# A small softmax's exponentials: from ScalarE's Exp to powers of e on GpSimd

### What is the reference?

```python
def _L0_cond_ref(x, embedding, W0, b0, W1, b1, W2, b2, weight, bias_k):
    h = jax.nn.gelu(embedding @ W0 + b0, approximate=False)
    h = jax.nn.gelu(h @ W1 + b1, approximate=False)
    att = jax.nn.softmax((h @ W2 + b2) / T, axis=-1)
    agg_w = jnp.einsum('bk,koi->boi', att, weight[..., 0])
    agg_b = att @ bias_k
    return jnp.einsum('boi,bih->boh', agg_w, x) + agg_b[:, :, None]

x = x + _L0_ffn_ref(_L0_cond_ref(x, cond_128, ...), ...)
x = x + _L1_ffn_ref(_L1_cond_ref(x, cond_128, ...), ...)
```

### What does the change do?

The Exp of ScalarE on the logits, with its accumulated sum, goes. VectorE adds the negated maximum to the logits (`shifted`), GpSimd raises e to that power into `ex`, and VectorE sums `ex`. The buffers `euler` and `shifted` lie in `agg`, which is unused so far. ScalarE's dummy Exp on `table_probe` stays.

```diff
+        euler, shifted = agg[0:STEPS, 0:2 * MODES], agg[0:STEPS, 2 * MODES:4 * MODES]
...
+        euler_ready, shifted_ready, powers_ready, sum_ready = (sem(n) for n in ("euler_ready", "shifted_ready", "powers_ready", "sum_ready"))
...
@@ GpSimd, at the start
+            pool.memset(euler, math.e).then_inc(euler_ready, 1)
             pool.memset(ones, 1.0)
...
+            pool.wait_ge(euler_ready, 1)
+            pool.wait_ge(shifted_ready, 1)
+            pool.tensor_tensor(ex.rearrange("p a k -> p (a k)"), euler, shifted, ALU.pow).then_inc(powers_ready, 1)
             pool.wait_ge(att_copied, 1)
...
@@ ScalarE
             nc.scalar.activation(table_probe[:, :], ident[:, 0:1], ACT.Exp)
-            act.wait_ge(dve_cond, 1)
-            for a in range(2):
-                nc.scalar.activation(ex[:, a, :], logits[:, a, :], ACT.Exp, bias=nmx2[:, a:a + 1],
-                                     accum_out=sum2[:, a:a + 1]).then_inc(act_cond, 1)
...
@@ VectorE
             nc.vector.tensor_reduce(nmx2, logits, AX.X, ALU.max, negate=True).then_inc(dve_cond, 1)
+            dve.wait_ge(dve_cond, 1)
+            nc.vector.tensor_tensor(shifted.rearrange("p (a k) -> p a k", a=2), logits, bcast(nmx2, 2, MODES), ALU.add)\
+                .then_inc(shifted_ready, 1)
             nc.vector.tensor_tensor(crow.rearrange("p (a o) -> p a o", a=2),
                                     psT[0:STEPS, 0, 0:P].rearrange("p (a o) -> p a o", a=2),
                                     bcast(cbs[0:STEPS, :], 1, 2), ALU.add).then_inc(dve_cond, 1)
             nc.vector.tensor_scalar(nbthr, bthrs, -1.0, None, ALU.mult).then_inc(dve_cond, 1)
-            dve.wait_ge(act_cond, 4)
+            dve.wait_ge(powers_ready, 1)
+            nc.vector.tensor_reduce(sum2, ex, AX.X, ALU.add).then_inc(sum_ready, 1)
+            dve.wait_ge(sum_ready, 1)
             nc.vector.reciprocal(rec2, sum2).then_inc(dve_cond, 1)
```

More of the change, by code:

```diff
@@ L26 @@
 from contextlib import ExitStack
+import math
 F32 = mybir.dt.float32
```

### What did one profiled run look like?

One profiled execution on the slowest core, in us unless ns is written; L12 is line 12 of the kernel. 1 busy time (PEld: TensorE's weight loads), 2 busy tenths in 40 slices (PEclk: granted clock), 3 DMA queues, 4 the chain that ended last, 5 costly groups with the idle time before them and its releaser, 6 DMA issues.

```text
span 292.4 us, 5326 instructions; the slowest of 8 cores (288.8 to 292.4 us)
## 1 busy us (share of the span) xinstructions
PE 283.8 (97%) x1713; PEld 276.4 (95%) x1713; DVE 165.5 (57%) x522; ACT 61.1 (21%) x139; POOL 100.4 (34%) x144
## 2 busy tenths in 40 slices
PE   7989979999999999999999999999999999999995
PEld 6889969999999999999999999999999999999995
DVE  0599326775658393825376574564736538285461
ACT  3578402111302021104641001010010101001000
POOL 3159930382534374143609530110302103030300
PEclk9999979999999999999999999999999999999999
DMA  6998392545044322849571490935829277300412
GB/s 176 284 329 296 92 305 108 151 116 153 2 136 101 86 67 92 188 162 171 152 153 68 119 179 25 218 55 142 155 77 188 37 178 118 121 25 0 146 72 73
DMA packets 30187, 38.85 MB, mean 133 GB/s; under 512 B 10496, under 2 KB 21328, under 8 KB 30160
## 3 DMA queue, kind: packets, MB, share of 16 engines
q1 hardware_dynamic: 29872, 38.04, 49.9%
q10 hardware_dynamic: 288, 0.47, 0.6%
HBM read 30.11 MB, written 8.40 MB: 132 GB/s over the span
## 4 chain that ended last, share of the span: by engine, by line
PE 87%; DMA 8%; issue 1%; DVE 1%; ACT 1%; SPq 0%; DVEq 0%; POOL 0%; POOLq 0%; ACTq 0%
PE psB L1017 61%; PE psT L996 10%; PE psB L1043 8%; DMA row_scratch<-outb 6%; PE psT L980 4%; PE psB L1121 3%; DMA row<-row_scratch 2%; PE psT L1050 1%; SPq L305 0%; ACT L578 0%; ACT res L581 0%; PE psB L1030 0%; PE psT L1059 0%; DVE Y L704 0%; DVE mixbuf L796 0%
## 5 line engine op out<-in xcount | busy, mean ns | idle before, releaser
L1017 PE MATMUL psB<-Whi,Yhi 128*128 128x384 f32 (+1 forms) x336 | 82.4, 345 | 0.0
L1017 PE MATMUL psB<-Wlo,Yhi 128*128 128x384 f32 (+1 forms) x336 | 80.4, 339 | 0.0
L1017 PE MATMUL psB<-Whi,Ylo 128*128 128x384 f32 (+1 forms) x336 | 80.2, 339 | 0.0
L1017 PEld LDWEIGHTS psB<-Whi,Yhi 128*128 128x128 f32 x336 | 59.9, 189 | 1.6 <-issue 0.2
L1017 PEld LDWEIGHTS psB<-Whi,Ylo 128*128 128x128 f32 x336 | 61.2, 189 | 0.0
L1017 PEld LDWEIGHTS psB<-Wlo,Yhi 128*128 128x128 f32 x336 | 61.1, 189 | 0.1
L444 POOL TENSOR_TENSOR res<-res,bias 128x256 f32<-128x256 f32 x32 | 23.0, 751 | 92.8 <-DMA res<-x_scratch 92.8
L890 DVE STREAM_TRANSPOSE HT<-weighted_low 32x32 f32<-32x32 f32 x176 | 35.6, 202 | 2.3
L765 DVE TENSOR_TENSOR outb<-psB,res 128x512 f32<-128x512 f32 (+1 forms) x33 | 20.7, 669 | 27.3 <-PE psB L1043 27.3
L422 POOL TENSOR_TENSOR Wlo<-stage,Whi 128x290 fp32r<-128x290 f32 (+1 forms) x28 | 29.9, 1103 | 17.1 <-DVE weighted_low L879 9.1
L996 PE MATMUL psT<-taps,conv_x 128*128 128x128 f32 x256 | 31.1, 275 | 0.0
(11 more groups left out here) (126 smaller groups left out, 268.4 us busy)
## 6 DMA issues: line engine op xcount, KB each, us to landing
stage<-in_l0w SPq DMA_DIRECT2D x8, 580.5 KB, 14.5
stage<-in_l1w SPq DMA_DIRECT2D x8, 580.0 KB, 8.7
x_scratch<-outb SPq DMA_DIRECT2D x8, 512.0 KB, 3.4
conv_x<-x_scratch SPq DMA_DIRECT2D x16, 256.0 KB, 7.1
res<-x_scratch SPq DMA_DIRECT2D x8, 512.0 KB, 7.2
conv_x<-x_scratch SPq DMA_DIRECT2D x16, 254.0 KB, 8.5
out<-outb SPq DMA_DIRECT2D x7, 512.0 KB, 2.9
Xraw<-in_x SPq DMA_DIRECT2D x6, 512.0 KB, 5.9
```

The source lines that it names most:

```text
L1017: last = mm(psB[:, 3 * par + b, 0:cols], y, w[:, k, BANK0[b]:BANK0[b] + cols], start=(k == 0 and y is yh and w is Whi), stop=(k == KT - 1 ...
```

### How long did it take before?

| | us |
|---|---|
| median of 3 runs | 292.15 (291.69 to 292.29) |
| profiled execution, its own time | 293.9 |
| its span, slowest core (core 6) | 292.4 |
| spans of the 8 cores | 288.8 to 292.4 |
| busy: TensorE / VectorE / GpSimd / ScalarE | 283.8 / 165.5 / 100.4 / 61.1 |

### What happened to the run time?

Run time went up by 1.1%.

The kernel with the change takes 295.81 us (median of 4 runs, 295.24 to 296.12) against 292.17 us before: ratio 1.0111, 95% interval 1.0085 to 1.0137. It is slower. Executions that took over 1.5% longer than the fastest of the same kernel are left out of all ratios and counts here. In the profiled execution the eight cores span 292.6 to 293.7 us, where before they spanned 288.8 to 292.4.

The account below looks back on a forecast made before the run. TensorE, busy for 97% of the span, was taken to bound the kernel. A power between 0.25 us gained and 0.45 lost, mostly swallowed by the row wait, summed to 0.0 to 0.2 us on 292.15: 292.2 us, between 291.4 and 293.3.

Parts of the forecast that it names:

- TensorE's start bounds the kernel: TensorE, busy 97% of the span: start-up changes count only by moving dense work's start, unless a later wait takes it back.
- the softmax lies on the path to it: Before the first large matmuls: softmax weights reach the attention matmul at 9.74; the large matmuls still wait at 16.07.
- VectorE's small operations cost about 0.28 us each: VectorE's softmax steps: maximum, subtraction and sum cost 0.84 us with hand-over, leaving the power 0.77 before anything is lost.
- a gain is capped by the fillers: TensorE before the attention matmul: fillers run to 9.45, so that matmul can come 0.29 us earlier at most.
- the power takes 0.5 to 1.2 us: GpSimd's power in the softmax: 0.5 to 1.2 us, so between 0.25 us gained and 0.45 lost.
- a power of 3 us or more: GpSimd's power, strongest way to a slower end: dense work 2.2 us or more late, about 293.6 us; no chance of its own.
- the wait of 1.99 us for the row: TensorE's idle time before 39.07 on the slowest core: swallows 0.29 us gained and most of 0.45 lost.

Follow-up runs that it names:

- the first experiments: Changed kernel with 17 fillers (294.03 us) or a subtraction for the power (292.27), and kernel before without its 8 fillers (294.28); kernel before beside them 292.25.

### Why was the prediction wrong?

The main cause, shown by the runs: GpSimd takes 2.90 us for a power of 8x16 elements, on the only path to the attention matmul, the first matmul on the softmax's weights. With a subtraction in the power's place, and everything else of the change kept, the kernel took 292.27 us against 292.25 before. The power costs in two ways. TensorE's filler matmuls end long before it, so TensorE stands idle for 2.54 us and then runs at 1.2 instead of 2.4 GHz for several microseconds at the head of its dense work; and the attention matmul itself comes later. With 17 fillers instead of 8, the power as long and the attention matmul as late as with the change, the clock stayed at 1.00 and the kernel took 294.03 us; a part of the 1.78 left there is the fillers themselves, which on a core that began slowly put the attention matmul at 13.36 us, where it came at 12.44 with 13 of them. The clock is the larger part. The change's 295.81 us stand for a slowest span of about 294.3 (an execution takes about 1.5 us more than its slowest span). In the profiles with the same power and 11 or 13 fillers instead of 8, cores whose clock stayed up spanned 290.6 to 291.6 us, and cores whose clock fell 292.2 to 294.2. Before, the slowest was at about 290.7 by the same working. So some 0.9 us of the 3.6 are lateness and some 2.7 are the clock; this split is an estimate worked out from the spans of cores, since no execution had the power with neither a fall of the clock nor fillers that outlast it.

- That TensorE's start bounds the kernel and that the softmax lies on the path to it: right. A later start and a slower clock there both came out at the end.
- That VectorE's small operations cost about 0.28 us each with their hand-over, 0.84 for the maximum, the added subtraction and the sum, and that the crossing to GpSimd costs little: right. With a subtraction in the power's place, the way from the negated maximum to the reciprocal took 1.16 us instead of 1.61, 0.95 of it outside GpSimd's operation.
- That a gain is capped by the fillers, which TensorE works off before the attention matmul: right. With the subtraction the attention matmul followed the fillers without a wait, and the time was the same.
- That the power takes 0.5 to 1.2 us: this is the step that failed first. It was taken from GpSimd's shortest operation on two tensors, 0.32 us for 64 elements a partition, with something added and no row of a power behind it. Measured are 2.90 us for 16 elements and 1.64 for 8, against 0.21 for a subtraction of 16 in the same place. A power is not an ordinary operation with a surcharge; by these two sizes it goes by the element, some 0.16 us each. The Trainium skill, "GPSIMD Engine Reference", section 4.1 "Engine selection", puts elementwise add, multiply and maximum of two inputs on GpSimd at about twice VectorE's time; here the subtraction of 8x16 took 0.21 us on GpSimd and VectorE's own add of that size 0.16, so 1.3 times. The power was not timed on VectorE.
- That a power of 3 us or more would take the kernel to about 293.6 us: the way to the slower end was named, and the power came out near it, but the price counted only the late start and put the clock at nothing; measured are 295.81. It left out that lateness behind fillers of fixed length is idle time for TensorE, after which its clock is lower. The kernel before with its eight fillers taken out, 2.27 us idle and nothing late, took 294.28 us. The trace before the change could have told this: on its slowest core, core 6, a clock of 0.50 followed the 1.99 us that TensorE waited, up to 39.07, for the row that is added to a mixed tile (lines below: stretch, its length, TensorE's busy time, instructions, granted clock, DMA share, GB/s). The Trainium skill, "TensorE: Matmul & The Clock Gate", section "What's actually happening", says that the slow clock is the default and activity releases it; these traces agree, with 0.50 granted after idle times of 2.27 and 2.54 us and 1.00 where 0.54 was left.

```profile
39.00:40.00 1.00, 0.93 (x7) 1.00 1.06 362
40.00:41.00 1.00, 1.00 (x6) 0.66 0.96 329
41.00:42.00 1.00, 1.00 (x5) 0.50 0.99 362
```

- That the wait of 1.99 us for the row swallows a loss: this failed too. It stood on core 6 of the profiled execution, which took 293.9 us where the timed runs took 291.69 to 292.29. Core 6 was the slowest there because of that wait and the fall of its clock behind it; core 5, which began alike and had no such wait, spanned 288.8 us against 292.4. The timed runs look like executions without such a fall: of 23 later ones of the kernel before, 21 had no core with a mean clock below 0.998, took 291.66 to 292.81 us and had a slowest span of 290.1 to 291.3, and the two others took 293.70 and 294.69. In the profile, spans like that are those of cores 1 to 4 (290.3 to 290.9), where TensorE began slowly, the eight fillers took 3.4 to 3.8 us and the attention matmul came at 11.2 to 11.6 rather than 9.74. They had no row wait to give back. Their slow fillers did hide a part of the power: on such cores its weights came only about 0.9 to 1.2 us after that.

### What carries over to other kernels?

Before moving a function to another engine, time it there at the size used; a price taken from the engine's ordinary operations can be off by a factor of ten (2.90 us against 0.21 for a subtraction of the same size). When a path beside TensorE grows longer, ask how long TensorE stands idle and at what clock it comes back, since that can cost more than the lateness, and size the fillers again for the new wait. And where the profiled execution is slower than the timed runs, check that its slowest core is a typical one before counting on the slack it shows.

### What was not expected of the hardware?

- GpSimd's power costs about 0.16 us for each element of a partition (1.64 us for 8, 2.90 for 16), by the two sizes measured, and one that follows another is no cheaper (2.89 for 16).
- Idle times well below the 2.54 us of the change were enough for TensorE's clock to fall, and not always: of the cores that had run at full speed, it fell after 1.88 us on all five that had it, after 1.43 us on three of seven, and after 0.54 us on none of seven. With the change it fell also on core 3, which had begun slowly and stood idle for only 0.92. The length of the fall left a mark on the spans; in the profiles with 11 and 13 fillers, cores that began at full speed spanned 290.6 to 290.8 us without a fall, 292.2 to 292.5 with a shorter one, and 293.7 to 294.2 with a longer one.
- TensorE began slowly on four of eight cores of the kernel before, with the granted clock shown as 1.00; only the fillers' 3.4 to 3.8 us instead of 2.05 gave it away.
- The kernel before has falls of the clock of its own: one core or more in two of 23 executions beside the first experiments, and in 15 of 18 beside those with 11 and 13 fillers, where its median was 294.61 us instead of 292.25. What set them off there no trace shows; on core 6 of the profile one followed an idle time of 1.99 us.
